# A Hawk and RWKV block on eight cores: GpSimd's large element-wise instructions go to VectorE and ScalarE

## The chip, the cores and the metric

The kernel runs on the 8 cores of one Trainium2 chip. Each core works on one of the 8 sequences of the batch, with the same weights, and no core talks to another. The time of an execution is that of the slowest core, in microseconds (us) on the device.

## What is computed

Only what the change touches or what stands around it is kept here. `x` is (8, 1024, 256); the hidden width H is 384.

```python
xn = layernorm(x)                                # over the 256 channels
# Hawk part
gate = xn @ Wg.T ;  u = xn @ Wi.T                # (1024, 384)
y  = causal_conv4(u) + conv_b                    # 4 taps, each channel alone
ig = sigmoid(y @ lru_Wi.T + lru_bi)
rg = sigmoid(y @ lru_Wg.T + lru_bg)
alpha = exp(-8.0 * softplus(lam) * rg)
beta  = sqrt(1.0 - alpha ** 2 + 1e-06)
h[t]  = alpha[t] * h[t-1] + (beta * ig * y)[t]   # a scan over the 1024 tokens
hawk  = (gelu(gate) * h) @ Wo.T
# RWKV channel mix: xr, xk are mixes of xn[t] and xn[t-1]
ffn   = sigmoid(xr @ W_r.T) * (relu(xk @ W_k.T) ** 2 @ W_v.T)
out   = x + hawk + ffn
```

## The kernel before

One program runs on each core, written out by hand: five engine programs in `hawk_rwkv_block`, each a fixed sequence that its engine works off in order, joined by semaphores (`wait_ge`, `then_inc`). An instruction that waits holds everything behind it on its engine. No loop over tiles is left to a scheduler.

The 1024 tokens of a core are two groups of 512, A (g = 0) and B (g = 1). All intermediate tiles are channel-major: 128 partitions by (3 or 2 blocks of channels) by 512 tokens. Only `x_in` and `xn` have tokens on the partitions, and TensorE turns `xn` round. Group A's layer norm is done in two halves of 256 tokens, B's as a whole.

The four weights `Wi`, `Wg`, `lru_Wi`, `lru_Wg` are used as a sum of two parts of reduced precision (fp32r): ScalarE rounds the raw weight to `w_hi` (`round_weight`, L511), and then the rest, raw minus `w_hi`, is written to `w_lo` (`split_weight`, L870, on GpSimd). Three products use them: hi*hi, lo*hi and hi*lo. The other weights are used in float32.

The order that matters for the change:

- **VectorE (DVE)**: statistics, variance and `normalise` of A's first half, then of the second half (L673, L679, L686, L689), `xt_lo` and the token differences (L696, L706), the mixes `mix_k` and `mix_r` (L713), `convolve(A)` (taps L734, `y_hi` L742, `y_lo` L746), statistics of B, `std` (L818), the start of softplus, `xn` of B, then the same for B. Then `hb *= a2` (L829), the scan of A (L833, 3 instructions), `z[A]` (L837), `acc` (L774, L841), `beta*y` (L844), and for each of the three channel blocks of B a product (L850) and a scan (L853), and the last block's `z` (L856). Last come the sums for the output (L782, L862).
- **ScalarE (ACT)**: rounding of weights, PSUM copies, Gelu, Tanh, Exp, Sqrt, with tables loaded ahead by a one-element probe (`preload_table`, L596). For B: `tanh_recurrence_gate` (L576) waits until the scan of A has been done, since it overwrites `a2`; then `decay` (L582), the Sqrt table, `half_beta` (L591), the Exp table and `tanh_input_gate` (L571).
- **GpSimd (POOL)**: the constants at the start, four `split_weight`, one power for B's `rstd` (L910), then `softplus_end` (L884 to L893), 19 instructions of 128x3 in a chain that ends in `half_c` and `full_c`; ScalarE's `decay(A)` (L582) waits for them, and `take_u(B)` (L538, L539) is queued behind it. Then the residual of A (L914), the squares of alpha of B into `a2` (L917) and `z[B]` of the first two channel blocks (L921).
- **TensorE (PE)**: `project_u`, `project_gate`, `project_k`, `project_r`, the two gate products, `project_v`, and the output products; at the end `project_out_B` takes `z[B]` block by block (k = 0, 1, 2), four instructions each.

All transfers are issued by SyncE; its order isn't touched. The weights are loaded into tiles that are free at that time (`Wi` and `Wg` into `hb[A]`, `lru_Wi` into `a2`, `lru_Wg` into `hb[B]`).

Of the kernel before, what the change touches and what calls it, by code (L numbers as in the profile page):

```python
# [57 lines left out]
def hawk_rwkv_block(nc: bass.Bass, x: bass.AP, x_t: bass.AP, weights: bass.AP, params: bass.AP, out_t: bass.AP, D, H):  # L58
# [20 lines left out]
    with ExitStack() as ctx:  # L79
# [92 lines left out]
        def pcol(name, k=0, n=1):  # L172
            at = PCOL[name][0]
            return par[:, at + k:at + k + n]
# [333 lines left out]
        def _(act):  # L508
# [70 lines left out]
            def decay(g, c):  # L579

                act.wait_ge(rg_taken[c], g + 1)
                e = nc.scalar.activation(alpha[:, c, :], a2[:, c, :], ACT.Exp, scale=half_c[:, c:c + 1],  # L582
                                         bias=half_c[:, c:c + 1])
                if g == A:
                    e = nc.scalar.activation(a2[:, c, :], a2[:, c, :], ACT.Exp, scale=full_c[:, c:c + 1],
                                             bias=full_c[:, c:c + 1])
                e.then_inc(alpha_ready, 1)
# [6 lines left out]
            def preload_table(function, n):  # L594

                nc.scalar.activation(table_probe[:, 1 + n:2 + n], table_probe[:, 0:1], function)  # L596
# [47 lines left out]
            for c in range(KH):  # L644
                tanh_recurrence_gate(B, c)
                if c:
                    decay(B, c - 1)
            decay(B, KH - 1)
            preload_table(ACT.Sqrt, 5)
            for c in range(KH):  # L650
                act.wait_ge(a2_ready[c], 1)
# [5 lines left out]
        def _(dve):  # L657
# [119 lines left out]
            def finish_A(c):  # L777
# [3 lines left out]
                dve.wait_ge(oA_ready, c + 1)  # L781
                V.tensor_tensor(acc[A][:, c, :], oA_psum[:, c, :], acc[A][:, c, :], ALU.add).then_inc(outA_ready, 1)  # L782

            def softplus_begin():

                dve.wait_ge(setup_act, 1)
                after(V.tensor_scalar(sp[:, 2, :], sp[:, 1, :], 2.0, None, ALU.add))
                after(V.reciprocal(sp[:, 3, :], sp[:, 2, :]))
                after(V.tensor_tensor(sp[:, 4, :], sp[:, 1, :], sp[:, 3, :], ALU.mult))
                V.tensor_tensor(sp[:, 5, :], sp[:, 4, :], sp[:, 4, :], ALU.mult).then_inc(quotient_ready, 1)  # L790
# [5 lines left out]
            statistics(0, A, first)  # L796
            variance(0, first)
            normalise(0, A, first)
            statistics(1, A, second)
            variance(1, second)  # L800
            normalise(1, A, second)
# [4 lines left out]
            after(V.scalar_tensor_tensor(out=sp[:, 0, :], in0=lam, scalar=-1.0, in1=lam, op0=ALU.mult, op1=ALU.min))  # L806
            V.tensor_scalar(half_bi[:, :], pcol("bi", 0, KH), 0.5, None, ALU.mult).then_inc(bias_ready, 1)
            V.tensor_scalar(half_bg[:, :], pcol("bg", 0, KH), 0.5, None, ALU.mult).then_inc(bias_ready, 1)
            split_xt(1, half_tokens[1])
            difference(1, half_tokens[1])  # L810
            mix_k(A)
            mix_r(A)
            convolve(A)
            dve.wait_ge(xt_ready, XT_STEP[2])
            statistics(2, B, every)
            variance(2, every)
# [18 lines left out]
            dve.wait_ge(h_ready, 1)  # L835
            dve.wait_ge(gate_taken, 1)
            V.tensor_tensor(z[A][:, :, :], z[A][:, :, :], hb[A][:, :, :], ALU.mult).then_inc(z_ready, 1)  # L837
            receptance_times_v(B)
            dve.wait_ge(v_taken, 2)
            dve.wait_ge(xres_loaded[B], 16)  # L840
# [6 lines left out]
            for c in range(KH):  # L847
# [4 lines left out]
                dve.wait_ge(xbB_ready[c], 1)  # L852
                V.tensor_tensor_scan(hb[B][:, c, :], alpha[:, c, :], hb[B][:, c, :], hb[A][:, c, T - 1:T],  # L853
                                     ALU.mult, ALU.add).then_inc(hB_ready[c], 1)
            dve.wait_ge(hB_ready[KH - 1], 1)
            V.tensor_tensor(z[B][:, KH - 1, :], z[B][:, KH - 1, :], hb[B][:, KH - 1, :], ALU.mult  # L856
                            ).then_inc(zB_ready[KH - 1], 1)
            finish_A(1)
            dve.wait_ge(residB_added, 1)
            for n, (c, t) in enumerate(end_parts):  # L860
# [3 lines left out]
        @block.gpsimd  # L864
        def _(pool):
            G = nc.gpsimd

            def split_weight(name):
                pool.wait_ge(w_hi_ready[name], 1)
                G.tensor_tensor(whole(w_lo, name), raw[name], whole(w_hi, name).bitcast(F32), ALU.subtract  # L870
                                ).then_inc(w_lo_ready[name], 1)

            steps = [4]

            def after(ins):

                steps[0] += 1
                ins.then_inc(setup_pool, 1)
                pool.wait_ge(setup_pool, steps[0])

            def softplus_end():

                pool.wait_ge(quotient_ready, 1)
                after(G.tensor_scalar(sp[:, 6, :], sp[:, 5, :], 1.0 / (2 * LOG1P_TERMS + 1), None, ALU.mult))  # L884
                for n in range(LOG1P_TERMS - 1, 0, -1):
                    after(G.tensor_scalar(sp[:, 6, :], sp[:, 6, :], 1.0 / (2 * n + 1), None, ALU.add))  # L886
                    after(G.tensor_tensor(sp[:, 6, :], sp[:, 6, :], sp[:, 5, :], ALU.mult))  # L887
                after(G.tensor_scalar(sp[:, 6, :], sp[:, 6, :], 1.0, 2.0, ALU.add, ALU.mult))
                after(G.tensor_tensor(sp[:, 7, :], sp[:, 6, :], sp[:, 4, :], ALU.mult))
                after(G.tensor_scalar(sp[:, 6, :], pcol("lam", 0, KH), 0.0, None, ALU.max))  # L890
                after(G.tensor_tensor(sp[:, 2, :], sp[:, 7, :], sp[:, 6, :], ALU.add))
                G.tensor_scalar(half_c[:, :], sp[:, 2, :], -4.0, None, ALU.mult).then_inc(decay_ready, 1)
                G.tensor_scalar(full_c[:, :], sp[:, 2, :], -8.0, None, ALU.mult).then_inc(decay_ready, 1)  # L893

            G.memset(ident[:, :], 0.0).then_inc(setup_pool, 1)
            pool.wait_ge(setup_pool, 1)
            G.affine_select(out=ident[:, :], in_=ident[:, :], compare_op=ALU.not_equal, fill=1.0, base=0,
                            pattern=[[-1, P]], channel_multiplier=1).then_inc(setup_pool, 1)
            G.memset(minus_half[:, :], -0.5).then_inc(setup_pool, 1)  # L899
            G.memset(table_probe[:, 0:1], 0.0)  # L900
            G.memset(eps_bias[:, :], EPS)
            G.memset(beta_bias[:, :], 0.25 * (1 + 2.0 ** -20)).then_inc(setup_pool, 1)
            pool.wait_ge(setup_pool, 4)
            split_weight("Wi")
            split_weight("Wg")
            split_weight("lru_Wi")
            split_weight("lru_Wg")

            pool.wait_ge(std_ready, 3)
            G.tensor_tensor(rstd[:, :], std[:, :], minus_half[:, :], ALU.pow).then_inc(rstd_ready, 1)  # L910
            softplus_end()
            pool.wait_ge(v_taken, 1)
            pool.wait_ge(xres_loaded[A], 16)
            G.tensor_tensor(acc[A][:, :, :], acc[A][:, :, :], x_res[A], ALU.add).then_inc(residA_added, 1)  # L914
            for c in range(KH):
                pool.wait_ge(alpha_ready, KH + 1 + c)
                G.tensor_tensor(a2[:, c, :], alpha[:, c, :], alpha[:, c, :], ALU.mult).then_inc(a2_ready[c], 1)  # L917
            pool.wait_ge(gate_taken, 2)
            for c in range(KH - 1):
                pool.wait_ge(hB_ready[c], 1)  # L920
                G.tensor_tensor(z[B][:, c, :], z[B][:, c, :], hb[B][:, c, :], ALU.mult).then_inc(zB_ready[c], 1)  # L921


# [40 lines left out]
```

## Time and profile before

| | us |
|---|---|
| median of 3 executions | 93.7 (92.96 to 93.88) |
| the profiled execution, whole | 94.64 |
| its span on core 1, the slowest | 92.9 |
| spans of the eight cores in it | 89.6 to 92.9 |

| engine, core 1 | busy us | share of the span |
|---|---|---|
| TensorE matmul | 82.1 | 88% |
| VectorE | 69.8 | 75% |
| ScalarE | 53.8 | 58% |
| GpSimd | 31.4 | 34% |

The profile is one execution, read on its slowest core (core 1). Times of its views count from the start of the span. A timeline row has the start, the time from the first instruction's start to the last one's end, the engine, line, operation and tiles, the count, and in brackets the idle time ahead and what ended it. Instructions of one engine overlap by some 0.05 to 0.1 us, so the distance of two starts is a little less than a duration.

### The profile page before, as it was taken

To read this page: it belongs to the slowest core of one execution; us is meant where nothing else is said; L and a number is where in the kernel's file an instruction comes from. 1 tells how busy PE (TensorE), PEld (TensorE's weight loads), DVE (VectorE), ACT (ScalarE), POOL (GpSimd) and SP (SyncE) were. 2 spreads that over 40 slices of the span, in tenths; PEclk is the share of its full clock that TensorE was granted. 3 is DMA by queue.
4 is the path that set the end of the run, shared out by engine and by line. 5 is a ranking of instruction groups with operands and counts; after the bars stand their busy time and mean duration, and the time that the engine had idled before them with its cause. 6 is when DMAs were issued, how large, how long until landed. Compare 5 with 4: busy or idle time off the path is not lost.

```text
span 92.9 us, 923 instructions; the slowest of 8 cores (89.6 to 92.9 us)
## 1 busy us (share of the span) xinstructions
PE 82.1 (88%) x304; PEld 56.5 (61%) x304; DVE 69.8 (75%) x104; ACT 53.8 (58%) x75; POOL 31.4 (34%) x40
## 2 busy tenths in 40 slices
PE   3941479999999999999999999999999999997950
PEld 3930379988544788888864784448864478741410
DVE  0260489999999997919923299999997877899960
ACT  6012275469946796185149999999209999410000
POOL 3000717560000089879840002920000870067000
PEclk9997555599999999999999999999999999999999
DMA  1979999840000000060000000000000000200035
GB/s 45 126 145 262 318 323 308 324 185 3 0 0 7 4 0 0 9 217 0 0 0 4 0 7 0 0 0 0 0 0 0 0 0 0 113 0 0 0 134 205
DMA packets 3652, 6.36 MB, mean 68 GB/s; under 512 B 448, under 2 KB 1728, under 8 KB 3648
## 3 DMA queue, kind: packets, MB, share of 16 engines
q1 hardware_dynamic: 3648, 6.31, 23.2%
q8 instruction: 2, 0.03, 0.2%
q14 instruction: 2, 0.02, 0.1%
HBM read 5.26 MB, written 1.05 MB: 68 GB/s over the span
## 4 chain that ended last, share of the span: by engine, by line
DVE 39%; ACT 17%; POOL 13%; DMA 9%; issue 8%; PE 7%; POOLq 2%; SPq 1%; DVEq 0%; ACTq 0%
DVE y L734 13%; DMA x_in<-x 9%; PE psA L291 5%; POOL sp L886 4%; DVE xk L713 4%; ACT alpha L582 3%; ACT L596 3%; DVE hb L833 3%; DVE std L818 2%; DVE y_hi L742 2%; DVE y_lo L746 2%; DVE stats L673 2%; POOL sp L887 2%; ACT a L576 2%; PE psB L291 2%
## 5 line engine op out<-in xcount | busy, mean ns | idle before, releaser
L734 DVE SCALAR_TENSOR_TENSOR y<-u,par,y 128x512 f32<-128x512 f32 x18 | 14.7, 859 | 5.2 <-ACT y L539 5.2
L870 POOL TENSOR_TENSOR w_lo<-hb,w_hi 128x768 fp32r<-128x768 f32 (+1 forms) x3 | 6.8, 2261 | 22.7 <-ACT w_hi L511 22.7
L291 PE MATMUL psA<-xt_hi,w_hi 128*128 128x256 f32 (+1 forms) x18 | 6.2, 448 | 4.0 <-ACT xt_hi L527 4.0
L291 PE MATMUL psA<-z,w_full 128*128 128x512 f32 x18 | 8.6, 603 | 0.7 <-POOL z L921 0.7
L673 DVE BATCH_NORM_STATS2 stats<-x_in 128x6 f32<-128x256 f32 x8 | 3.0, 417 | 7.2 <-DMA x_in<-x 7.2
L596 ACT ACT_TABLE_LOAD x6 | 7.7, 1283 | 0.8 <-PEq L956 0.7
L917 POOL TENSOR_TENSOR a<-alpha 128x512 f32<-128x512 f32 x3 | 4.1, 1366 | 11.0 <-ACT alpha L582 11.0
L291 PE MATMUL psC<-ksq,w_full 128*128 128x512 f32 x16 | 7.2, 592 | 0.0
L291 PEld LDWEIGHTS psA<-xt_hi,w_hi 128*128 128x128 f32 x18 | 4.0, 278 | 5.0 <-ACT w_hi L511 3.0
L576 ACT ACTIVATE a<-psA,half_bg 128x512 f32<-128x512 f32 x6 | 3.9, 689 | 5.0 <-DVE hb L833 4.1
L914 POOL TENSOR_TENSOR acc<-acc,x_in 128x1024 f32<-128x1024 f32 x1 | 3.5, 3457 | 9.9 <-DVE acc L774 9.9
L291 PE MATMUL psB<-y_hi,w_hi 128*128 128x512 f32 x18 | 6.7, 436 | 0.0
L582 ACT ACTIVATE alpha<-a,half_c 128x512 f32<-128x512 f32 x6 | 4.8, 813 | 3.1 <-POOL full_c L893 3.1
L291 PE MATMUL psA<-y_hi,w_hi 128*128 128x512 f32 x18 | 6.4, 418 | 0.0
L291 PEld LDWEIGHTS psA<-z,w_full 128*128 128x128 f32 x18 | 3.2, 189 | 5.1 <-issue 2.9
L291 PE MATMUL psB<-y_hi,w_lo 128*128 128x512 f32 x18 | 5.9, 391 | 0.0
L291 PE MATMUL psA<-y_hi,w_lo 128*128 128x512 f32 x18 | 5.9, 390 | 0.0
L853 DVE TENSOR_TENSOR_SCAN hb<-alpha,hb 128x512 f32<-128x512 f32 x3 | 5.6, 1875 | 0.1
L921 POOL TENSOR_TENSOR z<-z,hb 128x512 f32<-128x512 f32 x2 | 3.2, 1594 | 6.5 <-DVE hb L853 6.5
L713 DVE SCALAR_TENSOR_TENSOR xk<-xr,par,xt 128x512 f32<-128x512 f32 x4 | 5.1, 1319 | 0.1
L291 PE MATMUL psB<-ident 128*128 128x128 f32 x18 | 3.8, 398 | 1.5 <-POOL minus_half L899 1.5
L571 ACT ACTIVATE hb<-psB,half_bi 128x512 f32<-128x512 f32 x6 | 3.9, 684 | 2.0 <-PE psB L291 2.0
(112 smaller groups left out, 197.7 us busy)
## 6 DMA issues: line engine op xcount, KB each, us to landing
x_in<-x_t SPq DMA_DIRECT2D x2, 512.0 KB, 6.3
hb<-weights SPq DMA_DIRECT2D x2, 384.0 KB, 7.8
out_t<-acc SPq DMA_DIRECT2D x3, 256.0 KB, 2.1
a<-weights SPq DMA_DIRECT2D x1, 576.0 KB, 8.4
hb<-weights SPq DMA_DIRECT2D x1, 576.0 KB, 9.2
w_full<-weights SPq DMA_DIRECT2D x2, 256.0 KB, 8.7
x_in<-x SPq DMA_DIRECT2D x1, 512.0 KB, 11.0
w_full<-weights SPq DMA_DIRECT2D x1, 384.0 KB, 10.9
```

Source lines behind the costliest of these rows:

```text
L291: return nc.tensor.matmul(dst, lhs, rhs, start=start, stop=stop)
L571: nc.scalar.activation(hb[g][:, c, :], ig_psum[g][:, c, :], ACT.Tanh, scale=0.5, bias=half_bi[:, c:c + 1]).then_inc(ig_taken[c], 1)
L576: nc.scalar.activation(a2[:, c, :], rg_psum[g][:, c, :], ACT.Tanh, scale=0.5, bias=half_bg[:, c:c + 1]).then_inc(rg_taken[c], 1)
L582: e = nc.scalar.activation(alpha[:, c, :], a2[:, c, :], ACT.Exp, scale=half_c[:, c:c + 1], bias=half_c[:, c:c + 1])
L596: nc.scalar.activation(table_probe[:, 1 + n:2 + n], table_probe[:, 0:1], function)
L673: e = V.bn_stats(stats[:, j, :], x_in[g][:, j, :])
L713: e = V.scalar_tensor_tensor(out=dst[:, k, :], in0=xr[:, k, :], scalar=pcol(mu, k), in1=xt[:, k, before], op0=ALU.mult, op1=ALU.add)
L734: V.scalar_tensor_tensor(out=y[:, c, :], in0=u[:, c, at:at + T], scalar=pcol("conv_w", c * TAPS + n), in1=y[:, c, :], op0=ALU.mult, op1=AL ...
L853: V.tensor_tensor_scan(hb[B][:, c, :], alpha[:, c, :], hb[B][:, c, :], hb[A][:, c, T - 1:T], ALU.mult, ALU.add).then_inc(hB_ready[c], 1)
L870: G.tensor_tensor(whole(w_lo, name), raw[name], whole(w_hi, name).bitcast(F32), ALU.subtract).then_inc(w_lo_ready[name], 1)
L886: after(G.tensor_scalar(sp[:, 6, :], sp[:, 6, :], 1.0 / (2 * n + 1), None, ALU.add))
L917: G.tensor_tensor(a2[:, c, :], alpha[:, c, :], alpha[:, c, :], ALU.mult).then_inc(a2_ready[c], 1)
```

## The change

GpSimd keeps its constants, the power for `rstd` and `softplus_end`. Everything else leaves it:

- the four `split_weight` become VectorE instructions: `Wi` between the two halves of A's layer norm, `Wg` behind the three small parameter instructions, `lru_Wi` inside `convolve(A)`, `lru_Wg` between `convolve(A)` and the statistics of B;
- the residual of A (`acc[A] += x_res[A]`) goes to VectorE, behind `z[A]`;
- the three squares of alpha of B go to ScalarE, behind the last `decay`;
- the first two blocks of `z[B]` go to VectorE, each behind its own scan.

```diff
--- before.py
+++ after.py
@@ -646,6 +646,9 @@
                 if c:
                     decay(B, c - 1)
             decay(B, KH - 1)
+            for c in range(KH):
+                act.wait_ge(alpha_ready, KH + 1 + c)
+                nc.scalar.activation(a2[:, c, :], alpha[:, c, :], ACT.Square).then_inc(a2_ready[c], 1)
             preload_table(ACT.Sqrt, 5)
             for c in range(KH):
                 act.wait_ge(a2_ready[c], 1)
@@ -781,6 +784,11 @@
                 dve.wait_ge(oA_ready, c + 1)
                 V.tensor_tensor(acc[A][:, c, :], oA_psum[:, c, :], acc[A][:, c, :], ALU.add).then_inc(outA_ready, 1)
 
+            def split_weight(name):
+                dve.wait_ge(w_hi_ready[name], 1)
+                V.tensor_tensor(whole(w_lo, name), raw[name], whole(w_hi, name).bitcast(F32), ALU.subtract
+                                ).then_inc(w_lo_ready[name], 1)
+
             def softplus_begin():
 
                 dve.wait_ge(setup_act, 1)
@@ -796,6 +804,7 @@
             statistics(0, A, first)
             variance(0, first)
             normalise(0, A, first)
+            split_weight("Wi")
             statistics(1, A, second)
             variance(1, second)
             normalise(1, A, second)
@@ -806,11 +815,13 @@
             after(V.scalar_tensor_tensor(out=sp[:, 0, :], in0=lam, scalar=-1.0, in1=lam, op0=ALU.mult, op1=ALU.min))
             V.tensor_scalar(half_bi[:, :], pcol("bi", 0, KH), 0.5, None, ALU.mult).then_inc(bias_ready, 1)
             V.tensor_scalar(half_bg[:, :], pcol("bg", 0, KH), 0.5, None, ALU.mult).then_inc(bias_ready, 1)
+            split_weight("Wg")
             split_xt(1, half_tokens[1])
             difference(1, half_tokens[1])
             mix_k(A)
             mix_r(A)
-            convolve(A)
+            convolve(A, lambda g: split_weight("lru_Wi"))
+            split_weight("lru_Wg")
             dve.wait_ge(xt_ready, XT_STEP[2])
             statistics(2, B, every)
             variance(2, every)
@@ -835,6 +846,9 @@
             dve.wait_ge(h_ready, 1)
             dve.wait_ge(gate_taken, 1)
             V.tensor_tensor(z[A][:, :, :], z[A][:, :, :], hb[A][:, :, :], ALU.mult).then_inc(z_ready, 1)
+            dve.wait_ge(v_taken, 1)
+            dve.wait_ge(xres_loaded[A], 16)
+            V.tensor_tensor(acc[A][:, :, :], acc[A][:, :, :], x_res[A], ALU.add).then_inc(residA_added, 1)
             receptance_times_v(B)
             dve.wait_ge(v_taken, 2)
             dve.wait_ge(xres_loaded[B], 16)
@@ -852,9 +866,8 @@
                 dve.wait_ge(xbB_ready[c], 1)
                 V.tensor_tensor_scan(hb[B][:, c, :], alpha[:, c, :], hb[B][:, c, :], hb[A][:, c, T - 1:T],
                                      ALU.mult, ALU.add).then_inc(hB_ready[c], 1)
-            dve.wait_ge(hB_ready[KH - 1], 1)
-            V.tensor_tensor(z[B][:, KH - 1, :], z[B][:, KH - 1, :], hb[B][:, KH - 1, :], ALU.mult
-                            ).then_inc(zB_ready[KH - 1], 1)
+                dve.wait_ge(hB_ready[c], 1)
+                V.tensor_tensor(z[B][:, c, :], z[B][:, c, :], hb[B][:, c, :], ALU.mult).then_inc(zB_ready[c], 1)
             finish_A(1)
             dve.wait_ge(residB_added, 1)
             for n, (c, t) in enumerate(end_parts):
@@ -864,11 +877,6 @@
         @block.gpsimd
         def _(pool):
             G = nc.gpsimd
-
-            def split_weight(name):
-                pool.wait_ge(w_hi_ready[name], 1)
-                G.tensor_tensor(whole(w_lo, name), raw[name], whole(w_hi, name).bitcast(F32), ALU.subtract
-                                ).then_inc(w_lo_ready[name], 1)
 
             steps = [4]
 
@@ -901,24 +909,9 @@
             G.memset(eps_bias[:, :], EPS)
             G.memset(beta_bias[:, :], 0.25 * (1 + 2.0 ** -20)).then_inc(setup_pool, 1)
             pool.wait_ge(setup_pool, 4)
-            split_weight("Wi")
-            split_weight("Wg")
-            split_weight("lru_Wi")
-            split_weight("lru_Wg")
-
             pool.wait_ge(std_ready, 3)
             G.tensor_tensor(rstd[:, :], std[:, :], minus_half[:, :], ALU.pow).then_inc(rstd_ready, 1)
             softplus_end()
-            pool.wait_ge(v_taken, 1)
-            pool.wait_ge(xres_loaded[A], 16)
-            G.tensor_tensor(acc[A][:, :, :], acc[A][:, :, :], x_res[A], ALU.add).then_inc(residA_added, 1)
-            for c in range(KH):
-                pool.wait_ge(alpha_ready, KH + 1 + c)
-                G.tensor_tensor(a2[:, c, :], alpha[:, c, :], alpha[:, c, :], ALU.mult).then_inc(a2_ready[c], 1)
-            pool.wait_ge(gate_taken, 2)
-            for c in range(KH - 1):
-                pool.wait_ge(hB_ready[c], 1)
-                G.tensor_tensor(z[B][:, c, :], z[B][:, c, :], hb[B][:, c, :], ALU.mult).then_inc(zB_ready[c], 1)
 
 
 def kernel(L0_attn_x, L0_attn_Wg, L0_attn_Wi, L0_attn_conv_w, L0_attn_conv_b, L0_attn_lru_Wi, L0_attn_lru_bi,
```

What the change does to the order on two engines, at three places. The first is VectorE between the convolution of group A and `std` of group B. `stats`, `mean_var` and `std` belong to group B's layer norm; `y_hi` and `y_lo` are the two parts of A's convolution. Before:

```order
L734 SCALAR_TENSOR_TENSOR y<-u,par,y 128x512
L742 CAST y_hi<-y 128x512
L746 TENSOR_TENSOR y_lo<-y,y_hi 128x512 x2
L673 BN_STATS stats<-x_in 128x6 x4
L679 BN_AGGR mean_var<-stats 128x2 x4
L818 TENSOR_SCALAR std<-mean_var 128x4
```

And with the change:

```order
L737 SCALAR_TENSOR_TENSOR y<-u,par,y 128x512
L745 CAST y_hi<-y 128x512
L749 TENSOR_TENSOR y_lo<-y,y_hi 128x512 x2
L789 TENSOR_TENSOR w_lo<-hb,w_hi 128x1152
L676 BN_STATS stats<-x_in 128x6 x4
L682 BN_AGGR mean_var<-stats 128x2 x4
L829 TENSOR_SCALAR std<-mean_var 128x4
```

One instruction of 1152 elements, the low half of `lru_Wg`, now stands ahead of the statistics, and it waits for ScalarE's `w_hi`.

The second place is the end of VectorE's program: group B's three channel blocks, each a product and a scan (both write `hb`), with `z` the gated result that TensorE waits for. Before:

```order
L782 TENSOR_TENSOR acc<-psA,acc 128x512
L850 SCALAR_TENSOR_TENSOR hb<-hb,a 128x512
L853 SCALAR_TENSOR_TENSOR hb<-alpha,hb 128x512
L850 SCALAR_TENSOR_TENSOR hb<-hb,a 128x512
L853 SCALAR_TENSOR_TENSOR hb<-alpha,hb 128x512
L850 SCALAR_TENSOR_TENSOR hb<-hb,a 128x512
L853 SCALAR_TENSOR_TENSOR hb<-alpha,hb 128x512
L856 TENSOR_TENSOR z<-z,hb 128x512
L782 TENSOR_TENSOR acc<-psA,acc 128x512
```

And with the change:

```order
L785 TENSOR_TENSOR acc<-psA,acc 128x512
L864 SCALAR_TENSOR_TENSOR hb<-hb,a 128x512
L867 SCALAR_TENSOR_TENSOR hb<-alpha,hb 128x512
L870 TENSOR_TENSOR z<-z,hb 128x512
L864 SCALAR_TENSOR_TENSOR hb<-hb,a 128x512
L867 SCALAR_TENSOR_TENSOR hb<-alpha,hb 128x512
L870 TENSOR_TENSOR z<-z,hb 128x512
L864 SCALAR_TENSOR_TENSOR hb<-hb,a 128x512
L867 SCALAR_TENSOR_TENSOR hb<-alpha,hb 128x512
L870 TENSOR_TENSOR z<-z,hb 128x512
L785 TENSOR_TENSOR acc<-psA,acc 128x512
```

Two products for `z` stand between the scans, where GpSimd worked beside them.

The third is ScalarE between the decays of group B and the table for Sqrt, as a difference; the rows without a sign stand in both kernels (`a` is the tile `a2`).

```order
 L576 ACTIVATE a<-psA,half_bg 128x512
 L582 ACTIVATE alpha<-a,half_c 128x512 x2
+L651 ACTIVATE a<-alpha 128x512 x3
 L596 ACT_TABLE_LOAD
 L596 ACTIVATE table_probe<-table_probe 128x1
```

Three squares are queued ahead of the table load, and no further table load comes with them.

## Rows read from the trace of the kernel before

**Rows 1.** The page: TensorE's busy tenths in 40 equal slices of the span.

```profile
PE   3941479999999999999999999999999999997950
```

**Rows 2.** Timeline of TensorE, core 1 (start, us, engine, line, operation, idle before).

```profile
12.22 1.01 PE L291 MATMUL psA<-xt_hi,w_hi 128*128 128x256 f32 x3 [1.22 <-ACT xt_hi L527]
...
38.70 1.04 PE L328 MATMUL psC<-ident,xn 128*128 128x128 f32 x8
...
66.48 2.20 PE L291 MATMUL psA<-y_lo,w_hi 128*128 128x512 f32 x9
...
84.11 1.02 PE L291 MATMUL psB<-z,w_full 128*128 128x512 f32 x2
85.81 1.12 PE L291 MATMUL psA<-z,w_full 128*128 128x512 f32 x2 [0.68 <-POOL z L921]
...
87.63 1.11 PE L291 MATMUL psA<-z,w_full 128*128 128x512 f32 x2
```

**Rows 3.** Timeline of VectorE, core 1.

```profile
10.53 0.75 DVE L673 BATCH_NORM_STATS2 stats<-x_in 128x6 f32<-128x256 f32 x2 [4.01 <-DMA x_in<-x]
...
17.63 3.70 DVE L713 SCALAR_TENSOR_TENSOR xk<-xr,par,xt 128x512 f32<-128x512 f32 x2
21.26 1.40 DVE L713 SCALAR_TENSOR_TENSOR xr<-xr,par,xt 128x512 f32<-128x512 f32 x2
...
31.48 1.40 DVE L673 BATCH_NORM_STATS2 stats<-x_in 128x6 f32<-128x256 f32 x4
...
33.33 2.20 DVE L818 TENSOR_SCALAR std<-mean_var 128x4 f32<-128x4 f32 x1
...
41.80 1.23 DVE L696 TENSOR_TENSOR xt_lo<-xt,xt_hi 128x1024 fp32r<-128x1024 f32 x1 [2.08 <-ACT xt L531]
42.95 1.22 DVE L706 TENSOR_TENSOR xr<-xt 128x1024 f32<-128x1024 f32 x1
...
58.70 2.84 DVE L734 SCALAR_TENSOR_TENSOR y<-u,par,y 128x512 f32<-128x512 f32 x1
...
79.97 1.28 DVE L853 TENSOR_TENSOR_SCAN hb<-alpha,hb 128x512 f32<-128x512 f32 x1
...
81.88 2.17 DVE L853 TENSOR_TENSOR_SCAN hb<-alpha,hb 128x512 f32<-128x512 f32 x1
...
86.87 0.69 DVE L856 TENSOR_TENSOR z<-z,hb 128x512 f32<-128x512 f32 x1
87.48 0.68 DVE L782 TENSOR_TENSOR acc<-psA,acc 128x512 f32<-128x512 f32 x1
```

**Rows 4.** Timeline of GpSimd, core 1.

```profile
32.82 2.67 POOL L870 TENSOR_TENSOR w_lo<-hb,w_hi 128x1152 fp32r<-128x1152 f32 x1 [12.71 <-ACT w_hi L511]
35.60 1.04 POOL L910 TENSOR_TENSOR rstd<-std,minus_half 128x4 f32<-128x4 f32 x1
...
41.96 1.16 POOL L886 TENSOR_SCALAR sp<-sp 128x3 f32<-128x3 f32 x1
```

**Rows 5.** Timeline of ScalarE, core 1.

```profile
8.76 0.84 ACT L511 ACTIVATE w_hi<-hb 128x768 fp32r<-128x768 f32 x1 [3.22 <-DMA hb<-weights]
...
28.29 1.06 ACT L556 ACTIVATE ksq<-ksq 128x1024 f32<-128x1024 f32 x1
...
31.59 1.16 ACT L511 ACTIVATE w_hi<-hb 128x1152 fp32r<-128x1152 f32 x1
...
47.65 0.81 ACT L582 ACTIVATE alpha<-a,half_c 128x512 f32<-128x512 f32 x1 [3.09 <-POOL full_c L893]
...
69.70 1.27 ACT L576 ACTIVATE a<-psA,half_bg 128x512 f32<-128x512 f32 x2 [4.08 <-DVE hb L833]
...
73.67 1.28 ACT L596 ACT_TABLE_LOAD   x1
```

**Rows 6.** Core 2: timeline of ScalarE, the rounding of Wi.

```profile
8.09 0.84 ACT L511 ACTIVATE w_hi<-hb 128x768 fp32r<-128x768 f32 x1 [3.80 <-DMA hb<-weights]
```

**Rows 7.** Core 2: timeline of VectorE, statistics of A's second half.

```profile
8.94 0.75 DVE L673 BATCH_NORM_STATS2 stats<-x_in 128x6 f32<-128x256 f32 x2 [3.68 <-DMA x_in<-x]
```

## The prediction

> **What bounds the kernel now.** I read the page first, then the timelines of the four engines side by side, then the start on all eight cores. The page's row of tenths has TensorE at nine from slice 7 to slice 36 [rows 1]: from about 14 us on it runs without a gap until the last products. So work taken off another engine shows in the time only at the two ends: ahead of 14 us, and behind the last product that TensorE has in stock. At the end there is one wait, ahead of k = 1 of the output product (85.81), 0.68 us on GpSimd's z; k = 2 starts at 87.63, so one k takes 1.82 and its second half 0.91. The second half of k = 0 starts at 84.11; without a wait k = 1 would start at 84.11 + 0.91 = 85.02 and k = 2 at 86.84 [rows 2]. **The whole end can give back 0.8 us, 0.9% of the time, and no more.** Who sets it is seen in the brackets of the timelines: TensorE waits for GpSimd's z, ScalarE 4.08 us for VectorE's scan of A (69.70) and 3.09 us for GpSimd's last constant (47.65) [rows 2, 5]. That is a chain beside TensorE, which comes out a little late.
>
> What the reader is to see in the rows of VectorE is a second cost of GpSimd's work. Two mixes of 128x512 took 1.40 at 21.26 (0.74 for one alone), but 3.70 at 17.63; one tap took 2.84 at 58.70; std, 128x4, took 2.20 at 33.33, until 35.53; the scan takes 1.28 at 79.97 and 2.17 at 81.88 [rows 3]. Each time one large GpSimd instruction was running: beside std it ran from 32.82 to 35.49 [rows 4]. VectorE's instruction ends only behind it. I call this the lock.
>
> **The change, part by part.**
>
> *Prices.* A product of two SBUF tiles on VectorE takes, from start to start, 0.61 for 512 elements (86.87 to 87.48) and 1.15 for 1024 (41.80 to 42.95) [rows 3]. That is 1.055 ns an element: 0.88 for a split of 768, 1.28 for one of 1152, 1.15 for the residual. Added to VectorE: 2 x 0.88 + 2 x 1.28 + 1.15 + 2 x 0.61 = 6.7 us. Taken off by the lock: 2.3 at the mix, 2.0 at std, 2.1 at the tap, 2 x 0.89 at the scans, 8.2 us [rows 3]. So VectorE gets a little less work, not more, and what counts is where.
>
> The Trainium skill (Perfetto Trace Analysis, section Optimizing Scalar/DVE Operations) warns that moving operations between GpSimd and VectorE might not help, as they share a read port of SBUF. Taken alone that would leave the time at 93.7; the rows say that the lock costs more than the moved work, so this trace doesn't bear it out for the sum over the engine, though it may for the end.
>
> *Start: split of Wi.* VectorE now waits for ScalarE's w_hi of Wi ahead of the statistics of A's second half. TensorE at 12.22 waits, through ScalarE's xt_hi, for these statistics [rows 2], so a delay here moves everything. On core 1 w_hi is done at 8.76 + 0.84 = 9.60, the split clears VectorE at 9.63 + 0.88 = 10.51, and x has landed for 10.53 [rows 3, 5]: cost 0. On core 2 w_hi is done at 8.93 and the statistics started at 8.94: cost 0.9 [rows 6, 7]. The same two rows on the other cores give 0.5, 0.35, 0.05, 0.3, 0 and 0.35. As the slowest core counts, and core 2 was not it, I take +0.1, with 0 and 0.9 as bounds.
>
> *Splits of Wg and lru_Wi.* Hidden: with the mix at its own speed (2.3 us won at 17.63) VectorE gets to the convolution before all of u is there, so that the 0.88 and the 1.28 are paid out of the 2.3 and y_hi stays where it was. If that cover were gone, y_hi would come 2.2 later, still beside products that TensorE has in stock (a row of nines [rows 1]).
>
> *Split of lru_Wg.* w_hi is done at 31.59 + 1.16 = 32.75 [rows 5]. VectorE is free at 31.48 and now waits, splits until 32.78 + 1.28 = 34.06, and only then does what took it from 31.48 to 33.33, and std at 0.15: until 36.06. Before, the lock held std until 35.53, and the power for rstd began at 35.60 [rows 3, 4]. **So rstd comes 0.54 later.** The four tiles of xn follow from 36.64 + 0.54 = 37.18 on, at some 0.35 each (my estimate, a little over half of a 512-element instruction), the last at about 38.6; TensorE's transposes from 38.70 to 39.74 just find it [rows 2]. The softplus chain starts 0.54 later too. From 41.80 VectorE's two-input instructions stand in its way (1.16 instead of some 0.23 at 41.96 [rows 3, 4]); about two more of the chain's instructions fall behind that point. I take +0.61 for its end (bounds 0 and 1.2), and as much for ScalarE's first decay at 47.65, which waits for it [rows 5]. take_u(B) and the convolution of B move along.
>
> *Residual of A.* The tap at 58.70 no longer waits: 2.84 - 0.75 = 2.09 won [rows 3]. VectorE finishes the scan of A 2.09 - 0.61 = **1.48 earlier**. The residual itself (1.15) and z[A] then lie ahead of v_psum, which TensorE gives no earlier: hidden. The gate product that ScalarE needs next ran from 66.48 to 68.68, its first block of three done at about 67.3 [rows 2], ahead of the scan's new end at about 68.2. So ScalarE's tanh, at 69.70 before, starts at 68.22 [rows 5].
>
> *Squares on ScalarE.* ScalarE's square of 1024 elements took 1.06 [rows 5]. ScalarE took 0.84 for 768 and 1.16 for 1152, 0.83 ns an element, which makes 0.63 for 512, less 0.1 overlap: 3 x 0.52 = **1.55** in front of the table load. The row at 73.67 becomes 73.67 - 1.48 + 1.55 = 73.74. Before, GpSimd squared beside ScalarE's table load, so all of this is new on the path. The bounds are 1.5, and 2.4 if each goes like a decay (0.81 [rows 5]). What the tap won, ScalarE gives back; sqrt, table and tanh follow as before, 0.07 later.
>
> *Tail.* The two locked scans lose 0.89 each: -1.78 [rows 3]. Two products for z come in at 0.61 each, and as each waits for its scan the overlap of 0.08 to 0.11 goes too: +1.44. The first scan runs from 80.04 to 81.32, then z, product, scan and z again, until about 84.66, ahead of 85.02: TensorE's wait at k = 1 vanishes. z of block 2 is ready at 87.56 + 0.07 - 1.78 + 1.44 = 87.29; TensorE, free at 86.84, now waits there and starts k = 2 at 87.36 instead of 87.63: **-0.27**.
>
> *Sum.* Profiled core: 92.9 - 0.27 = 92.6 on the span; its execution took 94.64 and would take 94.4. With +0.1 for the start, -0.17 on the median of the runs: 93.7 - 0.2 = **93.5 us**.
>
> **The rivals.**
>
> 1. *The end comes to TensorE's limit.* If the constants are not late (the chain finds gaps between VectorE's instructions), the scan of A ends 2.09 earlier and the tail gains 0.27 + 0.61 = 0.88, capped at 0.8: 93.7 - 0.8 = 92.9. For it: 0.54 of the 0.61 rests on one wait. Against it: that wait is plain in the rows.
> 2. *VectorE's queue at the start.* If on the slowest core the rounding of Wi ends when x lands, as on core 2, all of 0.88 is paid: 93.7 + 0.9 - 0.3 = 94.3, slower than before. It decides from the point at which w_hi is less than 0.9 ahead of x; if w_hi is 0.35 behind x, it costs 1.25 and passes 1%. For it: six of eight cores pay something. Against it: cores 1 and 6 pay nothing.
> 3. *The squares are dear.* At 0.81 each they take 2.4 instead of 1.55: sqrt and all behind it come 0.9 later, 93.7 - 0.2 + 0.9 = 94.4. The Trainium skill (ScalarE: Activation LUTs, section Rules for kernel authors) puts multiplications on VectorE and not on ScalarE. Here the square took about the length of a copy, so the trace speaks for the lower price, but that they lie on the path is true either way.
> 4. *GpSimd wasn't what held the scans.* Then the scans stay at 2.17 and z comes on top: +1.44, 95.2. Five instructions that end with GpSimd's speak against it.
>
> **How the numbers follow.** Forecast with its neighbours (93.1 to 93.9) 0.52; rival 1 0.15; rival 2 0.15; rival 3 0.12; rival 4 0.02; the rest 0.04, of which the half-speed clock at the start can go either way. A measurement of this kernel can tell about 1%, 0.94 us, from no change. Rival 1 is capped below that, so faster by over 1% has 0.12; slower takes parts of rivals 2 and 3, and 4: 0.14; within 1%: 0.74. The range reaches from a little below TensorE's limit to rivals 2 and 3: 92.7 to 94.4.
>
> **What would show it.** std at about 0.15 but ending near 36.1 on core 1's scale, and ScalarE's first decay some 0.6 later against TensorE; the tap and the scans at 0.75 and 1.28; the scan of A 1.5 earlier; three squares of about 0.6 and the Sqrt table where it was; TensorE's wait moved from k = 1 to k = 2. The forecast is wrong if statistics of A's second half start late on the slowest core, or if the first decay isn't later.

## The result, and the profile after

| | before | changed |
|---|---|---|
| median of 17 executions each, us | 93.75 (92.96 to 94.09) | 94.18 (93.46 to 94.82) |
| ratio to before | | **1.0053**, 95% interval 1.0030 to 1.0075 |
| the profiled execution, whole | 94.64 | 94.41 |
| its span on the slowest core | 92.9 (core 1) | 92.6 (core 3) |
| VectorE busy in it | 69.8 | 66.6 |
| GpSimd busy in it | 31.4 | 11.2 |

The changed kernel is 0.4 us slower, and the one execution that was profiled is 0.2 us faster. Both are true, and the prediction came apart between them. The median was forecast at 93.5. In the lots of runs below a part of the executions was some 10 us longer, with some of the cores at a granted clock of about 0.8 over the whole; the ratios leave these out.

First the profiled execution, whose slowest core follows the forecast nearly row by row. TensorE, core 3 (the columns are those of [rows 2]):

```profile
12.43 1.01 PE L291 MATMUL psA<-xt_hi,w_hi 128*128 128x256 f32 x3 [1.20 <-ACT xt_hi L527]
...
38.70 1.03 PE L328 MATMUL psC<-ident,xn 128*128 128x128 f32 x8
...
84.12 1.02 PE L291 MATMUL psB<-z,w_full 128*128 128x512 f32 x2
84.98 1.02 PE L291 MATMUL psA<-z,w_full 128*128 128x512 f32 x2
85.84 1.02 PE L291 MATMUL psB<-z,w_full 128*128 128x512 f32 x2
87.39 1.13 PE L291 MATMUL psA<-z,w_full 128*128 128x512 f32 x2 [0.52 <-DVE z L870]
```

The wait at k = 1 is gone and stands at k = 2, which starts at 87.39 (forecast 87.36; 87.63 in [rows 2]). VectorE:

```profile
9.87 0.96 DVE L789 TENSOR_TENSOR w_lo<-hb,w_hi 128x768 fp32r<-128x768 f32 x1 [3.45 <-ACT w_hi L511]
10.75 0.74 DVE L676 BATCH_NORM_STATS2 stats<-x_in 128x6 f32<-128x256 f32 x2
...
17.85 1.42 DVE L716 SCALAR_TENSOR_TENSOR xk<-xr,par,xt 128x512 f32<-128x512 f32 x2
...
32.79 1.36 DVE L789 TENSOR_TENSOR w_lo<-hb,w_hi 128x1152 fp32r<-128x1152 f32 x1 [1.28 <-ACT w_hi L511]
...
35.91 0.17 DVE L829 TENSOR_SCALAR std<-mean_var 128x4 f32<-128x4 f32 x1
...
59.29 0.75 DVE L737 SCALAR_TENSOR_TENSOR y<-u,par,y 128x512 f32<-128x512 f32 x1
...
82.67 1.28 DVE L867 TENSOR_TENSOR_SCAN hb<-alpha,hb 128x512 f32<-128x512 f32 x1
...
86.64 0.69 DVE L870 TENSOR_TENSOR z<-z,hb 128x512 f32<-128x512 f32 x1
```

The mix, std, tap and scan that took 3.70, 2.20, 2.84 and 2.17 in [rows 3] take 1.42, 0.17, 0.75 and 1.28: the lock (a VectorE instruction stretched while a large one of GpSimd runs) is gone. ScalarE:

```profile
9.00 0.84 ACT L511 ACTIVATE w_hi<-hb 128x768 fp32r<-128x768 f32 x1 [3.54 <-DMA hb<-weights]
...
48.25 0.81 ACT L582 ACTIVATE alpha<-a,half_c 128x512 f32<-128x512 f32 x1 [3.67 <-POOL full_c L901]
...
68.21 1.26 ACT L576 ACTIVATE a<-psA,half_bg 128x512 f32<-128x512 f32 x2 [1.99 <-DVE hb L844]
...
72.05 1.67 ACT L651 ACTIVATE a<-alpha 128x512 f32<-128x512 f32 x3
73.73 1.28 ACT L596 ACT_TABLE_LOAD   x1
```

The first decay is 0.60 late (forecast 0.61, 47.65 in [rows 5]), the tanh 1.49 early (forecast 1.48), and the Sqrt table loads 0.06 late after three squares (forecast 0.07).

What differs is at the start, and it is seen in the first two rows of VectorE above. The statistics of A's second half have no bracket: they don't wait for x. In [rows 3] they waited 4.01 us, until x landed. The chain of waits of the changed kernel begins so (start, us, what):

```profile
1.63 7.34 DMA hb<-weights
8.97 0.02 issue
9.00 0.85 ACT w_hi L511
9.85 0.02 issue
9.87 0.96 DVE w_lo L789
10.83 0.67 DVE stats L676 x2
```

Before, it began with the transfer of x. Now weights, rounding and split stand there. In the trace of before, the statistics wait for x on all eight cores; in this one they start 0.91 to 0.92 us behind the end of ScalarE's rounding on all eight. That is rival 2. The question is what it costs on the slowest core of an execution, which one profile can't tell.

### The profile page after: what moved, and what is told of

The parts are those of the page before. It is cut to its first block, busy times and chain, and to the rows that moved or that the text cites. A ratio compares the mean times of both kernels' runs of the same rounds, so it can differ in the third digit from the quotient of the medians.

```text
span 92.6 us, 922 instructions; the slowest of 8 cores (89.2 to 92.6 us)
## 1 busy us (share of the span) xinstructions
PE 81.7 (88%) x304; PEld 56.3 (61%) x304; DVE 66.6 (72%) x111; ACT 55.3 (60%) x78; POOL 11.2 (12%) x30
## 4 chain that ended last, share of the span: by engine, by line
DVE 24%; PE 22%; ACT 19%; POOL 11%; issue 10%; DMA 8%; SPq 1%; DVEq 0%; POOLq 0%; ACTq 0%
PE psA L291 12%; DMA hb<-weights 8%; PE psB L291 5%; POOL sp L894 5%; DVE y L737 5%; DVE hb L867 4%; PE psC L291 4%; ACT alpha L582 3%; ACT L596 3%; POOL sp L895 3%; DVE hb L844 3%; DVE hb L864 2%; DVE stats L676 2%; ACT w_hi L511 2%; ACT a L576 2%
## 5 line engine op out<-in xcount | busy, mean ns | idle before, releaser
L737 DVE SCALAR_TENSOR_TENSOR y<-u,par,y 128x512 f32<-128x512 f32 x18 | 12.8, 746 | 6.4 <-ACT y L539 6.4
L789 DVE TENSOR_TENSOR w_lo<-hb,w_hi 128x768 fp32r<-128x768 f32 (+1 forms) x3 | 3.3, 1089 | 4.7 <-ACT w_hi L511 4.7
L913 POOL TENSOR_TENSOR rstd<-std,minus_half 128x4 f32<-128x4 f32 x1 | 1.0, 1045 | 34.6 <-DVE std L829 34.6
L511 ACT ACTIVATE w_hi<-hb 128x768 fp32r<-128x768 f32 (+1 forms) x3 | 2.8, 947 | 3.5 <-DMA hb<-weights 3.5
L291 PEld LDWEIGHTS psC<-ksq,w_full 128*128 128x128 f32 x16 | 3.0, 189 | 3.0 <-issue 2.9
L291 PE MATMUL psA<-xt_hi,w_lo 128*128 128x256 f32 (+1 forms) x18 | 4.8, 369 | 0.0
L291 PE MATMUL psB<-xt_hi,w_lo 128*128 128x512 f32 x12 | 4.8, 396 | 0.0
```

The source lines that it names most:

```text
L291: return nc.tensor.matmul(dst, lhs, rhs, start=start, stop=stop)
L511: nc.scalar.activation(whole(w_hi, name), raw[name], ACT.Copy).then_inc(w_hi_ready[name], 1)
L737: V.scalar_tensor_tensor(out=y[:, c, :], in0=u[:, c, at:at + T], scalar=pcol("conv_w", c * TAPS + n), in1=y[:, c, :], op0=ALU.mult, op1=AL ...
L789: V.tensor_tensor(whole(w_lo, name), raw[name], whole(w_hi, name).bitcast(F32), ALU.subtract).then_inc(w_lo_ready[name], 1)
```

## The experiments

Twelve runs in three lots. Kernels of one lot share a chip and the executions of the kernel before. All are ratios to it, with 95% intervals. "Ahead" and "behind" say where VectorE splits `Wi`: ahead of or behind the statistics of A's second half.

| run | start | squares | split of lru_Wg | ratio |
|---|---|---|---|---|
| *lot 1* e1 | Wi on GpSimd | ScalarE | ahead of std | 0.9991 (0.9957 to 1.0024) |
| e2 | Wi behind the statistics | ScalarE | ahead of std | 1.0001 (0.9966 to 1.0037) |
| e3 | before, Wi ahead | (before) | (before) | 1.0039 (1.0003 to 1.0075) |
| e4 | Wi ahead, twice | ScalarE | ahead of std | 1.0141 (1.0081 to 1.0201) |
| *lot 2* e8 | the change | ScalarE | ahead of std | 0.9996 (0.9967 to 1.0025) |
| e5 | Wi behind | ScalarE | behind std | 0.9984 (0.9959 to 1.0009) |
| e6 | Wi behind | VectorE | ahead of std | 0.9873 (0.9824 to 0.9923) |
| e7 | Wi behind | VectorE | behind std | 0.9929 (0.9898 to 0.9959) |
| *lot 3* e9 | the change | ScalarE | ahead of std | 1.0031 (0.9992 to 1.0069) |
| e12 | Wi on GpSimd | ScalarE | ahead of std | 0.9968 (0.9942 to 0.9995) |
| e10 | Wi ahead | VectorE | ahead of std | 0.9944 (0.9914 to 0.9973) |
| e11 | Wi behind | VectorE | ahead of std | 0.9897 (0.9858 to 0.9935) |

### The start: e1 to e4

e1 takes the split of Wi back to GpSimd and leaves the rest of the change:

```diff
 VectorE
             normalise(0, A, first)
-            split_weight("Wi")
 GpSimd
             pool.wait_ge(setup_pool, 4)
+            split_weight("Wi")
             pool.wait_ge(std_ready, 3)
```

> The changed kernel, with the split of Wi alone back on GpSimd. Queue at the start (the split holds the statistics of A's second half on VectorE): these statistics begin with x's landing again on every core, and only the tail's -0.3 us is left: 93.75 - 0.3 = 93.45 us, 0.7 below the changed kernel. Rival (the loss lies elsewhere, in the later moves, on cores or executions that the profile did not show): it stays at 94.2.

Its ratio is 0.62% below the changed kernel's 1.0053, 0.6 us. The statistics wait for x again on all eight cores; the slowest, core 3:

```profile
9.90 0.75 DVE L676 BATCH_NORM_STATS2 stats<-x_in 128x6 f32<-128x256 f32 x2 [3.79 <-DMA x_in<-x]
```

The two ratios are from different chips, and the interval of 0.33% each way holds 1 as well as the 0.997 expected, so this alone does not settle it. e12 repeats it beside the changed kernel in the same lot.

e2 keeps the split on VectorE, behind the two halves' statistics:

```diff
-            split_weight("Wi")
             statistics(1, A, second)
             variance(1, second)
+            split_weight("Wi")
             normalise(1, A, second)
```

> The changed kernel, with the split of Wi on VectorE moved behind the statistics and variance of A's second half, in the 0.36 us in which VectorE waits for std there. Queue at the start: ScalarE's std and xt_hi come with x's landing again, xn of the second half comes 0.5 us later, which TensorE does not need for another us: 93.45 us as without the split. Rival: VectorE's work at the start costs wherever it stands: 94.0 to 94.2.

1.0001, as e1 within its interval, but not clearly apart from the rival's 1.003. Its slowest core shows the split in what was idle time:

```profile
10.24 0.75 DVE L676 BATCH_NORM_STATS2 stats<-x_in 128x6 f32<-128x256 f32 x2 [4.05 <-DMA x_in<-x]
11.03 0.25 DVE L682 BATCH_NORM_AGGREGATE mean_var<-stats 128x2 f32<-128x6 f32 x2
11.19 0.93 DVE L789 TENSOR_TENSOR w_lo<-hb,w_hi 128x768 fp32r<-128x768 f32 x1
12.03 0.16 DVE L689 RECIPROCAL rstd<-std 128x2 f32<-128x2 f32 x1
```

and TensorE's product follows the statistics by the same 1.69 us as before (11.93 less 10.24; 12.22 less 10.53 in [rows 2, 3]). e1 and e2 took the same time within 0.3 us (the mean of e1 is 0.02 lower), so that the split on VectorE, in this place, costs at most that. That it costs in the other place is for e10 and e11 to show.

e3 is the kernel before with that split alone moved to VectorE, at the place of the change.

```diff
 VectorE
             normalise(0, A, first)
+            split_weight("Wi")
             statistics(1, A, second)
 GpSimd
             pool.wait_ge(setup_pool, 4)
-            split_weight("Wi")
             split_weight("Wg")
```

> The kernel before, with only the split of Wi moved to VectorE ahead of the second statistics. Queue at the start: 93.75 + 0.7 = 94.45 us (the 0.4 us lost by the whole change plus the 0.3 that its tail won). Rival (the later moves lose it): 93.75, no change.

1.0039: a loss by this edit alone, as the queue at the start says, but 0.37 us where 0.7 was expected, with an interval that just leaves out no loss. In its trace the statistics wait for the split on six cores, and on two still for x.

e4 puts a second instruction of the same size ahead of the split. It computes nothing that is used.

```diff
             normalise(0, A, first)
+            dve.wait_ge(w_hi_ready["Wi"], 1)
+            V.tensor_tensor(whole(w_lo, "Wg"), raw["Wi"], whole(w_hi, "Wi").bitcast(F32), ALU.subtract
+                            ).then_inc(w_twice, 1)
             split_weight("Wi")
...
+            dve.wait_ge(w_twice, 1)
             split_weight("Wg")
```

> The changed kernel, with a second instruction of the same size as the split of Wi ahead of it (it writes a place that is overwritten later). Queue at the start: the statistics wait for it on every core and in every execution, so the whole 0.88 us shows: 94.2 + 0.88 = 95.05 us. Rival (x lands late on the slowest core and hides part of it): 94.2 to 94.7.

1.0141 is 0.88% above the changed kernel's 1.0053, 0.83 us for an instruction of 0.87, but the two are from different chips. Within the lot it is 1.4 us above e1 and e2 (0.3 either way), and 0.87 of that is the second instruction, which leaves 0.5 us for the first. On all eight cores the statistics start 1.77 to 1.79 us behind the rounding, so nothing hides the second instruction. Its slowest core:

```profile
9.93 0.96 DVE L809 TENSOR_TENSOR w_lo<-hb,w_hi 128x768 fp32r<-128x768 f32 x1 [3.77 <-ACT w_hi L512]
10.80 0.95 DVE L790 TENSOR_TENSOR w_lo<-hb,w_hi 128x768 fp32r<-128x768 f32 x1
11.67 0.74 DVE L677 BATCH_NORM_STATS2 stats<-x_in 128x6 f32<-128x256 f32 x2
```

### The end: e8, e5, e6, e7

e8 is the changed kernel itself, in the lot of the next three.

> The changed kernel itself, beside three kernels in which its start is mended. It should repeat: 0.4 to 0.5% slower than before, ratio 1.005, and again no core on which the statistics of A's second half wait for x.

It took 0.9996, not 1.005: a miss. On six of its eight cores the statistics start 0.91 us behind the rounding; on the other two 0.99 and 1.13. The kernel before took 0.4 us more in this lot than in the first measurement, the changed one as much as there. How x and Wi land on the chip at hand may have a share in it; no run shows it.

e5: Wi behind the statistics (the edit of e2), and the split of lru_Wg behind std and the start of softplus. The second edit:

```diff
-            split_weight("lru_Wg")
             dve.wait_ge(xt_ready, XT_STEP[2])
             statistics(2, B, every)
...
             softplus_begin()
+            split_weight("lru_Wg")
             normalise(2, B, every)
```

> The changed kernel with the split of Wi behind the second statistics, and the split of lru_Wg moved behind std and the start of softplus of group B. If the late constants (0.61 us) are what keeps the end from TensorE's limit: std at about 33.5 on the scale of a core whose first xk product starts at 23.6, constants ready about 4 us earlier, the tanh of group B limited by its own product (67.3), z in time for k = 2, and the output's k = 2 starts 0.9 us earlier than before: 93.9 - 0.9 = 93.0, ratio 0.990. Rival (the squares on ScalarE alone set the end): k = 2 stays 0.3 earlier than before, ratio 0.997.

0.9984 instead of 0.990: a miss, with a part of its cause in the rows. std is done at 33.3 on the slowest core, as expected, but the start of softplus then waits until 34.73 for ScalarE's exponential, and now the split stands behind that; TensorE waits for it. Both rows of core 1, TensorE's and ScalarE's:

```profile
36.92 0.47 PE L291 MATMUL psA<-y_hi,w_hi 128*128 128x512 f32 x1 [0.22 <-DVE w_lo L789]
```

```profile
47.41 0.81 ACT L582 ACTIVATE alpha<-a,half_c 128x512 f32<-128x512 f32 x1 [2.49 <-POOL full_c L901]
...
67.80 1.29 ACT L576 ACTIVATE a<-psA,half_bg 128x512 f32<-128x512 f32 x2 [2.34 <-PE psA L291]
```

The constants are 0.8 us earlier, not 4, but that is enough: the tanh of B now waits for TensorE itself, and TensorE has hardly a wait at its end (0.1 us before the last pair). What is missing in the rows is the stall in TensorE's middle; the next two kernels show its size. The output's k = 2 starts 63.52 us behind the first xk product (the start of `project_k` of A), against 63.78 with the change and 64.03 before. These 0.51 us would make 0.995, and the measured time is 0.35 us above that, next to the rival's 0.997, whose 0.3 us at k = 2 the rows don't bear out.

e6: Wi behind the statistics, and the squares on VectorE, behind the residual of A. The second edit:

```diff
 ScalarE
-            for c in range(KH):
-                act.wait_ge(alpha_ready, KH + 1 + c)
-                nc.scalar.activation(a2[:, c, :], alpha[:, c, :], ACT.Square).then_inc(a2_ready[c], 1)
 VectorE
             V.tensor_tensor(acc[A][:, :, :], acc[A][:, :, :], x_res[A], ALU.add).then_inc(residA_added, 1)
+            for c in range(KH):
+                dve.wait_ge(alpha_ready, KH + 1 + c)
+                V.tensor_tensor(a2[:, c, :], alpha[:, c, :], alpha[:, c, :], ALU.mult).then_inc(a2_ready[c], 1)
```

> The changed kernel with the split of Wi behind the second statistics, and the three squares on VectorE behind the residual of A instead of on ScalarE. If the squares on ScalarE are what gives the tap's gain back: the Sqrt table loads 1.5 us earlier, z of block 2 is ready ahead of TensorE, and k = 2 starts 0.9 us earlier than before: 93.0, ratio 0.990. Rival (VectorE has no room there, the sums for v come late and with them beta*y): ratio 0.995 to 1.0.

0.9873, the first that beats the kernel before by over 1%. On its slowest core (5) ScalarE loads the Sqrt table right behind the last decay, and VectorE squares in time that it had:

```profile
69.67 1.52 ACT L582 ACTIVATE alpha<-a,half_c 128x512 f32<-128x512 f32 x2
71.21 1.28 ACT L596 ACT_TABLE_LOAD   x1
```

```profile
70.00 1.93 DVE L851 TENSOR_TENSOR a<-alpha 128x512 f32<-128x512 f32 x3
71.84 1.21 DVE L774 SCALAR_TENSOR_TENSOR acc<-acc,psC 128x1024 f32<-128x1024 f32 x1
```

TensorE then has no wait at its end at all:

```profile
83.13 1.02 PE L291 MATMUL psB<-z,w_full 128*128 128x512 f32 x2
83.99 1.02 PE L291 MATMUL psA<-z,w_full 128*128 128x512 f32 x2
84.85 1.02 PE L291 MATMUL psB<-z,w_full 128*128 128x512 f32 x2
85.71 1.02 PE L291 MATMUL psA<-z,w_full 128*128 128x512 f32 x2
```

From its first xk product (22.65) to k = 2 it takes 63.06 us, 0.97 less than before. The rule of the Trainium skill that the prediction weighed for rival 3 (ScalarE: Activation LUTs, section Rules for kernel authors: multiplications on VectorE) is borne out here, though not by the length of the instruction: the squares take 1.67 on ScalarE and 1.93 on VectorE, and it is the engine on the path that they must leave. e6 differs from the changed kernel in two edits; what the squares alone are worth is read below from e9 and e10.

e7 has the second edits of e5 and e6 together, with Wi behind the statistics.

> Both of the last two edits together. If TensorE's own work is the limit behind its start (0.8 to 0.9 us below the kernel before), both together bring no more than one: 93.0, ratio 0.990. Rival (the two gains add): 92.4, ratio 0.984.

0.9929: no better than e6, so the gains don't add, but it does not reach 0.990 either. On its slowest core (5) k = 2 is 63.57 us behind its first xk product, 0.51 more than in e6. It has e5's stall of TensorE on the split of lru_Wg: up to it, both kernels' products start at the same distances from the first xk product (8.26 and 8.27 us behind it), the stalled one 0.40 later (13.01 and 13.41), and from 13.7 on all of them 0.5 later, to the end. Less that stall, e5 (63.52) and e7 (63.57) are at e6's 63.06: earlier constants and squares off ScalarE each reach the same limit, and it is TensorE's own work.

One thing stays open here. From the first xk product to the end of the span e5 and e7 take the same, 68.73 and 68.77 us on their slowest cores, and yet e5's executions are 0.46 us longer (0.2 to 0.7). Their order of instructions up to that product is the same, so that the difference is neither in the squares nor in the constants, and no run says what it is.

### The cost of the start in the same rounds: e9, e12, e10, e11

e9 is the changed kernel a third time; e12 is e1 again; e10 is e6 with the split of Wi back ahead of the second statistics; e11 is e6 again.

> The changed kernel a third time. So far it took 0.5% more than before on one chip and the same on another, while its own time was 94.2 and 94.1 us: it was the kernel before that moved (93.75 and 94.15). Queue at the start: the changed kernel waits for Wi and the split, the one before for x's landing, so the ratio depends on how x lands on the chip, between 0.997 and 1.008, most likely 1.003. Rival (the 0.5% is plain and the second measurement an outlier): 1.005 again.

> The changed kernel with the split of Wi alone back on GpSimd, again, now beside the changed kernel in the same rounds. Queue at the start: 0.4 to 0.7 us below the changed kernel, ratio to before 0.997. Rival (the split costs nothing on most chips): the same as the changed kernel within 0.2 us.

> The squares on VectorE, with the split of Wi ahead of the second statistics as in the changed kernel. Its end is TensorE's limit, 0.97 us below before. Queue at the start: 0.4 to 0.7 us above the same kernel with the split behind the statistics, ratio to before 0.994. Rival (no cost at the start): ratio 0.989, equal to the other.

> The best version so far (split of Wi behind the second statistics, squares on VectorE), again: k = 2 of the output 63.06 us behind the first xk product instead of 64.03 before, so ratio 0.989 if the start costs nothing against before; 0.985 or less only if the start gains too.

All four came out where the queue at the start puts them: 1.0031, 0.9968, 0.9944 and 0.9897, against 1.003, 0.997, 0.994 and 0.989. The two pairs differ in the split of Wi alone: 0.63% (0.59 us) and 0.47% (0.44 us). The intervals in the table meet in each pair, but the executions of both kernels compared directly give 0.61 us (0.3 to 0.9) and 0.46 us (0.2 to 0.8), both clear of nothing. The traces say the same: the statistics of A's second half start at 9.62 and 9.66 us in e9 and e10, as means over the eight cores, and at 9.14 and 9.19 in e12 and e11. e9 and e10 differ in the squares alone: moving them from ScalarE to VectorE is worth 0.83 us (0.5 to 1.1). The slowest cores of e10 and e11:

```profile
9.52 0.96 DVE L786 TENSOR_TENSOR w_lo<-hb,w_hi 128x768 fp32r<-128x768 f32 x1 [2.93 <-ACT w_hi L511]
10.40 0.75 DVE L673 BATCH_NORM_STATS2 stats<-x_in 128x6 f32<-128x256 f32 x2
```

```profile
10.04 0.75 DVE L673 BATCH_NORM_STATS2 stats<-x_in 128x6 f32<-128x256 f32 x2 [3.85 <-DMA x_in<-x]
```

## Why the prediction was wrong

**The step that failed is the split of Wi at the start**, the term "+0.1, with 0 and 0.9 as bounds". Its mechanism was right, and stood as rival 2 with 0.15; its size was wrong. The sign that the prediction named for it, statistics that start late on the slowest core, is there, but small in the profiled execution: 0.22 us (10.75 against 10.53). Measured in the same rounds it is 0.59 and 0.44 us, and 0.37 in e3. The forecast sum was -0.27 + 0.1; with 0.4 to 0.6 in that place it is 0.1 to 0.3 us slower than before. The three measurements of the changed kernel gave +0.5, -0.04 and +0.3 us. With the tail's -0.27 that makes 0.8, 0.2 and 0.6 for the start: 0.5 on average, as in the pairs, but the first one, the result above, has 0.2 us more than they explain.

The term was read from the cores that were slow in one execution. On cores 1 and 6 it was 0, but which core is slowest changes from one execution to the next. Seven more traces of kernels in which the statistics still wait for x let me count: over 64 cores of eight executions, a split ahead of them would have held them by 0.36 us on average, from 0 to 1.08, on 49 of the 64. The last of an execution's eight starts of the statistics would have come later by 0 to 0.86, by 0.43 on average. The profile of before, by itself, had the mean of its eight cores, 0.31; that would have been the better term, though still below the 0.44 to 0.59 measured.

Nor do the statistics alone set which core is slowest. In the trace of before, cores 1 and 5 start them at the same 10.53 us, and their spans are 92.9 and 92.4. From that start to the first xk product the same work takes 13.07 us on core 1 and 11.57 on core 0, and over the 112 cores of the fourteen traces 11.5 to 13.1. Between these two cores the difference is TensorE's clock. Six products of 128x256 in the middle of that stretch, before, on core 1 and then on core 0:

```profile
16.44 1.48 PE L291 MATMUL psA<-xt_hi,w_hi 128*128 128x256 f32 x6
```

```profile
13.68 0.84 PE L291 MATMUL psA<-xt_hi,w_hi 128*128 128x256 f32 x6
```

The granted clock of core 1 is 0.50 (1.2 GHz, the lower of its two levels) from 10 to 18 us and 1.00 (2.4 GHz) behind that; on core 0 it is 0.50 only from 10 to about 13 us. On both it fell while TensorE waited for `xt_hi` (2.79 us ahead of 10.02 on core 1, 1.07 ahead of 10.03 on core 0), and rose again while its products ran without a gap. The prediction put this under "the rest". It does not explain the loss: with the split ahead of the statistics that stretch takes 12.36 us on average, without it 12.29. But it moves a single core by up to three times the term in question, so that one profile could hardly give it.

Point by point of the rest:

- *What bounds the kernel*: right. TensorE runs without a gap in the middle, and only the ends count. The end's limit was put at 0.8 us; e6, which has no wait there, gives 0.97. One k without a wait takes 1.72 (83.99 to 85.71), not the 1.82 that was read behind a wait.
- *The lock*: right that it goes, all four rows; wrong in two details. Of the five stretched instructions only std ends with GpSimd's (35.53 and 35.49 us); the mix and the tap end 0.55 us behind GpSimd's end and the scans 1.09, so they get most or all of their own work done only then. And the sum left out a sixth, at the start of softplus (0.15 with the change), and so had VectorE's busy time 1.5 us lower, where it fell by 3.2, from 69.8 to 66.6. VectorE and GpSimd before, core 1:

```profile
13.98 1.80 DVE L806 SCALAR_TENSOR_TENSOR sp<-par 128x3 f32<-128x3 f32 x1
```

```profile
81.40 1.56 POOL L921 TENSOR_TENSOR z<-z,hb 128x512 f32<-128x512 f32 x1 [5.36 <-DVE hb L853]
```

- *Splits of Wg and lru_Wi hidden*: right, y_hi of A's last block starts at 29.88 on the slowest core, 29.93 before.
- *Split of lru_Wg, constants +0.61*: right, 0.60.
- *Squares +1.55 on the path*: right as a sum, and e9 and e10 show the path. They took 1.67 together; the decays end 1.50 earlier and the table loads 0.06 later, which makes 1.56.
- *Tail -0.27*: right. From the first xk product to k = 2 it is 64.03 before and 63.78 after.
- *Rival 1* (the constants not late): did not come, they were late. Its arithmetic held: in e5 they come earlier, and the wait at the end is all but gone. *Rivals 3 and 4*: excluded by the rows above.
- *Chances*: the interval of the first measurement lies wholly within 1% of no change, which had 0.74, and 94.18 lies inside the range. The sign was missed, and so were the neighbours of the forecast (93.1 to 93.9, with 0.52); the time came out nearest to rival 2 (94.3), the one with the start's full price.

Open is why the kernel before took 0.4 us more in lot 2 than in the first measurement while the changed one did not. That before waits for x and the changed one for Wi fits, but there is no trace of before from lot 2.

## What to carry to other kernels

An instruction that is moved to an engine with time to spare takes its wait along, and holds everything queued there: ask first what is queued behind it and what starts from that, then whether the engine has time. Two places later in the program (behind the statistics and variance instead of ahead of them) the same split cost nothing that could be measured. And where the slowest of several cores counts and starts scatter, take a term at the start from all cores, not from those that were slowest once.

## What was not expected of the hardware

That removing locks of 8 us from VectorE gained 0.27 us was forecast; that its one queue position costs more than all of them gave was not. Little in the rows themselves was new: the forecast times of the profiled core's constants, tanh, Sqrt table, last z and k = 2 came within 0.05 us. The small softplus instructions on GpSimd still stretch beside VectorE's two-input instructions, as at this row of the changed kernel, core 3, where 0.23 is usual:

```profile
42.01 1.12 POOL L894 TENSOR_SCALAR sp<-sp 128x3 f32<-128x3 f32 x1
```

The Trainium skill (SBUF — State Buffer, section Who interferes with whom) has a VectorE instruction with two inputs in SBUF contend with a GpSimd instruction that reads SBUF, over a shared read interface, and calls the contention an exclusive lock. The trace agrees with it, in the rows of before and in this one: VectorE's two-input instruction of 128x1024 runs from 41.81 to 43.04, and GpSimd's ends at 43.13.
